# A transformer layer on eight cores: an earlier mask, narrower reciprocals, a later load of V's weights, an earlier output projection and a second norm on one engine

## The diff under test

Five edits. (1) The diagonal block's mask is applied right after the previous head group's two copies, ahead of its reciprocal, product and weight sums. (2) The four heads' denominators are put on four strips of 32 partitions, so that the reciprocal has 128 columns instead of 512; four more small matmuls (`pe_spread`, with the new constant `selh`) spread the reciprocals, and the product reads them from PSUM. A weight sum that falls on a head group's last block goes ahead of the product. (3) Wk is laid out and awaited by quarter, Wv is loaded once the fourth x tile has landed, V runs three tiles behind K, and two more x tiles are asked for ahead of the constants. (4) The first two Wo products of token half 0 run before and after the last denominators are spread; Wo's loads and own-token loads wait for the last tanh instead of the last context. (5) The second norm's five pieces that GpSimd took are VectorE's.

```diff
     sel = np.zeros((128, 128), dtype=np.float32)
     sel[0::32, :] = 1.0
-    wk = np.ascontiguousarray(np.asarray(ins["Wk"], dtype=np.float32).reshape(16, 128, 512).transpose(1, 0, 2))
+    selh = np.zeros((128, 4, 128), dtype=np.float32)
+    selh[[0, 32, 64, 96], [0, 1, 2, 3]] = 1.0
+    wk = np.ascontiguousarray(np.asarray(ins["Wk"], dtype=np.float32).reshape(16, 128, 4, 128).transpose(1, 2, 0, 3))
...
-        sb("L2", "rc_sb", [128, 512], F32)
+        sb("L2", "rc_sb", [128, 128], F32)
+        sb("L2", "selh_sb", [128, 512], F32)
...
+    VLAG = 3
...
     def kv_sp(self, sp):
         s, sb, ap = self.s, self.sb, self.ap
-        sp.dma_start(out=sb["xt0"][:], in_=ap["x_all"][0:128, :]).then_inc(s["xt_ld0"], 16)
-        sp.dma_start(out=sb["xt1"][:], in_=ap["x_all"][128:256, :]).then_inc(s["xt_ld1"], 16)
-        for src, dst in [("ident", "ident_sb"), ("ones", "ones_sb"), ("bd4", "bd4_sb"), ("bd32", "bd32_sb"),
-                         ("rot_pt", "rot_pt_sb"), ("bo_fm", "bo_fm_sb")]:
+        self.load_x(sp, 0)
+        self.load_x(sp, 1)
+        sp.dma_start(out=sb["ident_sb"][:], in_=ap["ident"]).then_inc(s["id_ld"], 16)
+        self.load_x(sp, 2)
+        self.load_x(sp, 3)
+        for src, dst in [("rot_pt", "rot_pt_sb"), ("ones", "ones_sb"), ("bd4", "bd4_sb"), ("bd32", "bd32_sb"),
+                         ("bo_fm", "bo_fm_sb")]:
             sp.dma_start(out=sb[dst][:], in_=ap[src]).then_inc(s["c_ld"], 16)
         self.load_cs(sp, 0)
-        self.load_cs(sp, 1)
-        for t in range(2, self.NT):
-            sp.wait_ge(s["ln_ap"], t - 1)
-            sp.dma_start(out=sb[f"xt{t % 2}"][:],
-                         in_=ap["x_all"][t * 128:(t + 1) * 128, :]).then_inc(s[f"xt_ld{t % 2}"], 16)
+        for t in range(4, self.NT):
+            self.load_x(sp, t)
+            if t == 4:
+                self.load_cs(sp, 1)
             if t >= 8 and t % 4 == 3:
                 self.load_cs(sp, t // 4)
+
+    def load_x(self, sp, t):
+        s = self.s
+        if t >= 2:
+            sp.wait_ge(s["ln_ap"], t - 1)
+        sp.dma_start(out=self.sb[f"xt{t % 2}"][:],
+                     in_=self.ap["x_all"][t * 128:(t + 1) * 128, :]).then_inc(s[f"xt_ld{t % 2}"], 16)
...
-                        in_=ap["wk"][:, i * 2048:(i + 1) * 2048]).then_inc(s["wk_ld"], 16)
+                        in_=ap["wk"][:, i * 2048:(i + 1) * 2048]).then_inc(s[f"wk_ld{i}"], 16)
+        g.wait_ge(s["xt_ld1"], 32)
         for i in range(4):
             g.dma_start(out=sb["wvb"][:, i * 2048:(i + 1) * 2048],
                         in_=ap["wv"][:, i * 2048:(i + 1) * 2048]).then_inc(s["wv_ld"], 16)
...
     def kv_act(self, a):
         s, sb, NT = self.s, self.sb, self.NT
-        for t in range(-6, NT + 1):
+        for t in range(-6, NT + 1 + self.VLAG):
             if 0 <= t + 5 < NT:
                 u = t + 5
                 b = 4 * (u % 2)
...
                 a.activation(out=sb[f"ln1tm{u % 2}"][:], in_=sb[f"xt{u % 2}"][:], func=AF.Identity,
                              scale=sb["lsc"][:, b + 2:b + 3], bias=sb["lsc"][:, b + 3:b + 4]
                              ).then_inc(s["ln_ap"], 1)
-            if t >= 1:
-                a.wait_ge(s["v_mm"], t)
-                a.activation(out=sb["vtm"][:, (t - 1) * 512:t * 512], in_=self.v_bank[(t - 1) % 2],
+            if t > self.VLAG:
+                n = t - 1 - self.VLAG
+                a.wait_ge(s["v_mm"], n + 1)
+                a.activation(out=sb["vtm"][:, n * 512:(n + 1) * 512], in_=self.v_bank[n % 2],
                              func=AF.Copy).then_inc(s["v_ev"], 1)
...
     def kv_pe(self, pe):
         s, sb, NT = self.s, self.sb, self.NT
-        pe.wait_ge(s["c_ld"], 96)
-        for t in range(-4, NT):
+        pe.wait_ge(s["id_ld"], 16)
+        for t in range(-4, NT + self.VLAG):
             ch, g = t // 4, t % 4
             lnfm = sb[f"lnfm{ch % 2}"]
-            if t >= 0:
-                if t == 0:
-                    pe.wait_ge(s["wk_ld"], 64)
+            if 0 <= t < NT:
+                if t < 4:
+                    pe.wait_ge(s[f"wk_ld{t}"], 16)
                 pe.wait_ge(s["tpe0"], 4 * ch + 4)
                 pe.wait_ge(s["tpe1"], 4 * ch + 4)
                 if t >= 2:
                     pe.wait_ge(s["kro_raw"], t - 1)
                 for dc in range(16):
-                    mm = pe.matmul(self.k_bank[t % 2], sb["wkb"][:, dc * 512 + g * 128:dc * 512 + g * 128 + 128],
+                    mm = pe.matmul(self.k_bank[t % 2], sb["wkb"][:, g * 2048 + dc * 128:g * 2048 + dc * 128 + 128],
                                    lnfm[:, dc * 512:(dc + 1) * 512], start=(dc == 0), stop=(dc == 15))
                 mm.then_inc(s["k_mm"], 1)
             if t + 4 < NT:
...
                         tr = pe.transpose(self.tp[j][:, i * 128:(i + 1) * 128],
                                           sb[f"ln1tm{u % 2}"][:, dc * 128:(dc + 1) * 128], sb["ident_sb"][:])
                     tr.then_inc(s[f"tp{j}"], 1)
-            if t >= 0:
+            if t >= self.VLAG:
+                n = t - self.VLAG
+                if n == 0:
+                    pe.wait_ge(s["wv_ld"], 64)
+                if n >= 2:
+                    pe.wait_ge(s["v_ev"], n - 1)
+                for dc in range(16):
+                    mm = pe.matmul(self.v_bank[n % 2], self.lnfm_tile(n)[:, dc, :], sb["wvb"][:, dc * 512:(dc + 1) * 512],
+                                   start=(dc == 0), stop=(dc == 15))
+                mm.then_inc(s["v_mm"], 1)
+            if 0 <= t < NT:
                 if t == 0:
-                    pe.wait_ge(s["wv_ld"], 64)
-                if t >= 2:
-                    pe.wait_ge(s["v_ev"], t - 1)
-                for dc in range(16):
-                    mm = pe.matmul(self.v_bank[t % 2], lnfm[:, dc * 512 + g * 128:dc * 512 + g * 128 + 128],
-                                   sb["wvb"][:, dc * 512:(dc + 1) * 512], start=(dc == 0), stop=(dc == 15))
-                mm.then_inc(s["v_mm"], 1)
+                    pe.wait_ge(s["c_ld"], 80)
...
                 qk(*blocks[m + 1][:3])
             if m >= 2:
+                if m >= 4 and blocks[m - 4][4]:
+                    self.pe_spread(pe, blocks[m - 4][6])
                 self.pe_pv(pe, *blocks[m - 2])
-        self.pe_den(pe, 31)
...
         rows = slice(0, 128) if hg >= 4 else slice(0, 32)
-        pe.matmul(self.bc_bank, sb["sel_sb"][rows, :], sb["den_sb"][rows, :],
-                  start=True, stop=True).then_inc(s["den_bc"], 1)
+        for h in range(4):
+            mm = pe.matmul(self.psS[32 * h:32 * h + 32, 0:128], sb["sel_sb"][rows, 0:32],
+                           sb["den_sb"][rows, h * 128:(h + 1) * 128], start=True, stop=True, skip_group_check=True)
+        mm.then_inc(s["den_bc"], 1)
+
+    def pe_spread(self, pe, hg):
+
+        s, sb = self.s, self.sb
+        pe.wait_ge(s["den_rc"], hg + 1)
+        if hg:
+            pe.wait_ge(s["ctx"], hg)
+        for h in range(4):
+            mm = pe.matmul(self.bc_bank[:, h * 128:(h + 1) * 128], sb["selh_sb"][:, h * 128:(h + 1) * 128],
+                           sb["rc_sb"][:], start=True, stop=True)
+        mm.then_inc(s["rc_bc"], 1)
...
         self.dve_mask(v, 0, 0)
         for k, g, b, first, last, n, hg in self.blocks():
-            if k and b == k:
-                self.dve_mask(v, n, hg)
             if last:
                 v.wait_ge(s["pv"], n + 1)
                 if hg:
...
                 if hg:
                     v.wait_ge(s["ctx"], hg)
                 v.tensor_copy(out=sb["ctx_sb"][:], in_=self.ctx_bank).then_inc(s["ctx_cp"], 1)
-                if hg < 3:
-                    self.dve_mask(v, n + 1, hg + 1)
+                if hg + 1 < 32:
+                    self.dve_mask(v, n + 1 if hg + 1 < 4 else n + 2, hg + 1)
                 v.wait_ge(s["den_bc"], hg + 1)
-                v.reciprocal(sb["rc_sb"][:], self.bc_bank).then_inc(s["den_rc"], 1)
-                v.wait_ge(s["den_rc"], hg + 1)
+                if hg:
+                    v.wait_ge(s["rc_bc"], hg)
+                v.reciprocal(sb["rc_sb"][:], self.psS[:, 0:128]).then_inc(s["den_rc"], 1)
+                if n % 2 == 0 and n // 2 < self.n2:
+                    self.dve_scale_ahead(v, n // 2)
+                v.wait_ge(s["rc_bc"], hg + 1)
                 v.wait_ge(s["ctx_cp"], hg + 1)
                 out = (sb["ctxb"][:].rearrange("p (h n) -> p h n", n=1024)
                        [:, 4 * g:4 * g + 4, k * 128:(k + 1) * 128])
                 v.tensor_tensor(out, sb["ctx_sb"][:].rearrange("p (h q) -> p h q", q=128),
-                                sb["rc_sb"][:].rearrange("p (h q) -> p h q", q=128),
+                                self.bc_bank.rearrange("p (h q) -> p h q", q=128),
                                 ALU.mult).then_inc(s["ctx"], 1)
-            if n % 2 == 0 and n // 2 < self.n2:
+            if n % 2 == 0 and n // 2 < self.n2 and not last:
                 self.dve_scale_ahead(v, n // 2)
...
+    def wo_order(self):
```

(101 more changed lines are left out.)

## What the kernel has to compute

```python
def attn(hidden_states, Wq, Wk, Wv, Wo, bo):        # T=4096, D=2048, H=16, G=4, head size 128
    q, k, v = hidden_states @ Wq, hidden_states @ Wk, hidden_states @ Wv
    q, k = _rope(q), _rope(k)
    k, v = jnp.repeat(k, REP, axis=1), jnp.repeat(v, REP, axis=1)     # REP = 4
    scores = (jnp.einsum('bhtd,bhsd->bhts', q, k) + _alibi(t)[None]) / math.sqrt(DQ)
    scores = 30.0 * jnp.tanh(scores / 30.0)
    scores = jnp.where(causal[None, None], scores, -jnp.inf)
    probs = jax.nn.softmax(scores, axis=-1)
    return jnp.einsum('bhts,bhsd->bhtd', probs, v)... @ Wo + bo

def ffn(x, w_gate_up, w_proj):                      # hidden size 8192
    gate, up = jnp.split(x @ ternary_quant(w_gate_up).T, 2, axis=-1)
    return rms_norm(jax.nn.silu(gate) * up) @ ternary_quant(w_proj).T

x = x + attn(_layernorm(x), ...)                    # x: (2, 4096, 2048) float32
x = x + ffn(_layernorm(x), ...)
```

## Where the time went without the edit

| | before |
|---|---|
| time, median of 3 runs | 2763.12 us (2763.10 to 2766.03) |
| the profiled execution's own time | 2764.76 us |
| its span on the slowest core (core 1) | 2762.9 us |
| spans of the other cores | 2753.4 to 2758.4 us |
| PE, DVE, ACT, POOL busy | 2420.0, 1758.0, 1571.1, 368.3 us |
| granted TensorE clock, mean, core 1 | 0.942 |

### One profiled run, no edit

One profiled execution on the slowest core, in us unless ns is written; L12 is line 12 of the kernel. 1 busy time (PEld: TensorE's weight loads), 2 busy tenths in 40 slices (PEclk: granted clock), 3 DMA queues, 4 the chain that ended last, 5 costly groups with the idle time before them and its releaser, 6 DMA issues.

```text
span 2762.9 us, 39173 instructions; the slowest of 8 cores (2753.4 to 2762.9 us)
## 1 busy us (share of the span) xinstructions
PE 2420.0 (88%) x13508; PEld 1057.5 (38%) x13508; DVE 1758.0 (64%) x2238; ACT 1571.1 (57%) x1264; POOL 368.3 (13%) x438
## 2 busy tenths in 40 slices
PE   1999997656666666799899999999999999999999
PEld 1555442111221222244244444444444444444444
DVE  3777355666666666234877777777777777656564
ACT  2555213356667777844266666666666666646462
POOL 0000000000000000000322322222223222000000
PEclk9999997687888888999899999999999999999999
DMA  7443344222332332177244444444444446555550
GB/s 176 150 150 138 67 73 72 39 42 51 54 61 46 60 65 51 17 165 194 44 72 70 69 69 70 69 70 69 69 70 70 70 71 118 123 107 123 107 115 31
DMA packets 63120, 231.21 MB, mean 84 GB/s; under 512 B 7760, under 2 KB 8144, under 8 KB 58832
## 3 DMA queue, kind: packets, MB, share of 16 engines
q0 software_dynamic: 42624, 155.21, 34.0%
q1 hardware_dynamic: 20304, 73.50, 7.6%
HBM read 367.09 MB, written 16.78 MB: 139 GB/s over the span
## 4 chain that ended last, share of the span: by engine, by line
PE 73%; DVE 10%; issue 8%; ACT 6%; DMA 2%; SPq 1%; DVEq 0%; POOL 0%; ACTq 0%; POOLq 0%
PE pq L1195 23%; PE pq L1259 16%; PE pf4t L1195 6%; PE pq L436 4%; PE pq L568 4%; PE pq L869 4%; DVE rc_sb L757 4%; ACT p4b L735 4%; PE pq L630 3%; DVE part L790 3%; PE pf4t L458 2%; PE pf5t L458 2%; ACT u L724 2%; PE pf7t L1085 2%; PE pf7t L709 2%
## 5 line engine op out<-in xcount | busy, mean ns | idle before, releaser
L1195 PE MATMUL pq<-ln2x,slots 128*128 128x512 bf16 x1968 | 526.6, 383 | 10.9 <-DVE ln2x L984 10.8
L724 ACT ACTIVATE u<-pq 128x2048 f32<-128x2048 f32 (+1 forms) x144 | 249.9, 1735 | 232.1 <-PE pq L635 171.9
L1195 PE MATMUL pq<-ln2x,slotsb 128*128 128x512 bf16 x1280 | 338.7, 379 | 0.0
L1259 PE MATMUL pq<-hn,slots 128*128 128x512 bf16 x1472 | 319.7, 379 | 0.0
L1070 ACT ACTIVATE ab<-slots 128x2048 bf16<-128x2048 bf16 x122 | 232.3, 1904 | 133.7 <-DVE slots L1154 79.5
L1151 DVE TENSOR_TENSOR ab<-ab,sc 128x2048 bf16<-128x2048 bf16 x192 | 278.3, 1449 | 20.7 <-DVE ab L1149 0.9
L1195 PEld LDWEIGHTS pq<-ln2x,slots 128*128 128x128 bf16 x1968 | 189.7, 98 | 231.7 <-issue 28.6
L1318 ACT ACTIVATE sqb<-hn 128x512 bf16<-128x512 bf16 x128 | 80.6, 629 | 319.0 <-DVE hn L1338 224.9
L1149 DVE TENSOR_TENSOR ab<-ab,th 128x2048 bf16<-128x2048 bf16 x192 | 237.5, 1237 | 26.2 <-DVE th L1127 25.9
L735 ACT ACTIVATE p4b<-u 128x2048 bf16<-128x2048 f32 (+1 forms) x144 | 253.3, 1760 | 0.0
L1072 ACT ACTIVATE slots<-slots 128x2048 bf16<-128x2048 bf16 x122 | 233.1, 1910 | 11.7 <-ACT ab L1070 0.7
(11 more groups left out here) (140 smaller groups left out, 3281.0 us busy)
## 6 DMA issues: line engine op xcount, KB each, us to landing
slots<-w POOLq DMA_DIRECT2D x122, 512.0 KB, 5.1
slotsb<-w POOLq DMA_DIRECT2D x70, 512.0 KB, 5.2
xt<-x_all SPq DMA_DIRECT2D x32, 1024.0 KB, 6.0
aw<-w POOLq DMA_DIRECT2D x64, 512.0 KB, 6.2
wqh<-wq POOLq DMA_DIRECT2D x16, 512.0 KB, 6.3
xt_own<-xt_own SPq DMA_DIRECT2D x16, 512.0 KB, 7.5
x1s<-x SPq DMA_DIRECT2D x16, 512.0 KB, 6.9
x1l<-x1s SPq DMA_DIRECT2D x16, 512.0 KB, 6.4
```

The source lines that it names most:

```text
L724: a.activation(out=sb[f"u4{n % 2}"][:, 0:1280 if own[n] else 2048], in_=src, func=AF.Tanh, scale=CS).then_inc(s["tanh"], 1)
L1195: mm = pe.matmul(self.f1_out(m, tc), self.slot(m)[:, dc * 128:(dc + 1) * 128], self.half("ln2x", dc, tc), start=(dc == 0), stop=(dc == 15))
L1259: mm = pe.matmul(self.f2_bank[2 * (d % 2) + tc], w[:, k * 128:(k + 1) * 128], hn[:, hc * OWN + tc * 512:hc * OWN + tc * 512 + 512], start= ...
```

## A guess before measuring

Attention was taken as bound by no engine, with ScalarE idle mostly behind TensorE's wait for the mask. Gains of 160 (attention), 9 (first loads), 7 (Wo hand-over) and 3 (second norm) sum to 179 us, so 2584 us, range 2550 to 2630.

## On the chip

Run time went down by 6.0%.

The changed kernel takes 2596.8 us (2596.78 and 2596.79 us in two executions) against 2763.1 us: a ratio of 0.9395, 95% interval 0.9367 to 0.9422, so 166 us or 6.0% faster. Comparisons here leave out executions in which the cores of one die ran at a lower clock than the others. The profiled execution took 2596.79 us; its slowest core (core 7) has a span of 2594.9 us, the others 2584.4 to 2594.0 us.

The account below looks back on a forecast made before the run.

Parts of the forecast that it names:

- Attention: Attention stage: with the mask ahead of reciprocal, product and weight sum, it loses about 160 us of ScalarE's 232 us idle.
- The reciprocal: VectorE in attention: a reciprocal of a quarter of the columns should cost about 0.85 us instead of 3.37 us.
- The low clock after each stall: TensorE in attention: after each stall for the mask the granted clock is low, so the next scores are slow too.
- ScalarE, forecast to set the pace: Attention: the added spread, about 1 us of TensorE a head group, fits beside ScalarE, which then sets the pace.
- The residue in the short head groups: Attention's first two query groups stay partly bound by VectorE, counted as a residue of 1 to 3 us a head group.
- The first loads: Kernel start: first x tiles wait 31 us on a queue shared with both weights; V's weights later gives 9 us less.
- The hand-over to Wo: From last reciprocal to Wo's first matmul: 4.5 us, and the copy and spread ahead, are filled; 7 us less.
- The second norm: Second norm: subtractions without GpSimd beside them return about 10 us on VectorE, five moved pieces cost 7; 3 us less.
- The way to a slower kernel: Attention: spread waits on VectorE's weight sums, TensorE's clock stays low, attention takes about 800 us; end near 2840 us, chance 0.02.

## Review

### Why the prediction was right

The forecast was 2584 us (2550 to 2630); 2596.8 us was measured. Its sum was 179 us, the result 166 us.

**Attention, forecast 160 us, measured 157.9 us: right, and the cause is shown.** The forecast said that no engine bounds the stage, that TensorE's wait for the mask (163.6 us in 28 head groups) leaves ScalarE without scores, and that the wait exists because the mask is queued behind a reciprocal, a product and often a weight sum on VectorE. The main cause of the measured outcome is the mask's place in VectorE's program order: moving it, and nothing else, made the kernel 145 us faster (2615.0 to 2617.3 us against 2760.4 to 2762.5 us), and leaving the mask out altogether gave the same time (2615.9 to 2619.3 us). TensorE's wait for the mask was 1.0 us in the changed kernel. ScalarE's idle time before tanh fell from 232.1 us to 85.6 us with the move alone and to 74.2 us with the whole change. That forecast and measurement agree to 2 us is partly luck, as the residue below shows.

**The reciprocal, forecast as part of the same 160 us without a price of its own.** With 128 columns it took 0.96 us, where 0.85 us was forecast and 3.36 us was before. Alone, with the mask left behind it, it gave 28 us (2731.0 to 2734.1 us). Between the mask moved alone (2615.0 to 2617.3 us) and the whole change (2596.8 us) lie 18 to 21 us, and 7 to 10 us of them are what the other three edits gave by themselves (2753.05 us against 2760.4 to 2762.5 us); so beside the moved mask the reciprocal, with its spread and the reordered weight sum, is worth 8 to 13 us by times. By the traces it is 12 us: attention's last product with V starts at 1021.2 us with the mask moved alone and at 1007.4 us after the whole change, 13.8 us sooner, and 2.1 us of that come from its earlier start (456.7 and 454.6 us). Its gain and the mask's overlap because both shorten what stands ahead of the mask.

**The low clock after each stall, forecast to go with the stalls: right.** With the mask moved alone the granted clock between 700 and 900 us rose from 0.85 to 0.99. After a stall of 6.05 us the scores' four matmuls took 1.89 us at a granted clock of 0.50 (the low level, 1.2 GHz); at 1.00 (the high one, 2.4 GHz) they take 1.02 us. How the gain splits between the wait and the clock is not separated by any run.

**ScalarE, forecast to set the pace once the stalls are gone: right from the fifth of the eight query groups on.** In the seventh, over a head group of six full blocks and a diagonal one, tanh started at 843.72 and again at 869.23 us in the changed kernel, 25.5 us; ScalarE's own work in it is 6 x (1.88 + 1.90) + 1.24 + 1.26 = 25.2 us. In the fifth a head group took 17.7 us for 17.6 us of such work, in the third 11.1 for 10.1 us, and in the second 12.0 for 6.3 us (from one mask to the next).

**The residue in the short head groups: right in place, wrong in size, and the sum met partly by luck.** The forecast said that the first two query groups stay partly bound by VectorE, counted 1 to 3 us of idle time a head group, and left 72 of the 232 us. 74.2 us were left, and 53.5 of them lie before 600 us. But the eight head groups of the first two query groups hold 44.2 us of waiting for scores (before 533 us), 5.5 us each, and the other 24 about 21 us, under 1 us each; 1 to 3 us in the first eight alone would have left 8 to 24 us. With weight sums that read one of 16 column groups, and so take 0.27 us instead of 3.67 us, the idle time fell to 52.0 us, TensorE's wait for VectorE's copy of the denominators from 25.8 to 6.2 us and the time to 2567.7 and 2568.8 us, so VectorE's queue is a part of the residue, as forecast. The other 52 us were not taken apart.

**The first loads, forecast 9 us, measured 3.1 us: the term that was mis-sized.** The forecast took the third x tile's 31 us wait as the price, and put it down to a queue shared with both weights. The x tiles do not share a queue with them (in the first 62 us the software queue moved 4.19 MB, the size of both weights, and the x tiles went through the hardware queue); what they share is the 16 DMA engines, busy for 0.83 of the first 60 us before and 0.91 after. VectorE's norm statistics of the third to the sixth tile show the loads in the trace after:

```profile
27.56 2.47 DVE L504 BATCH_NORM_STATS2 bst<-xt 128x6 f32<-128x512 f32 x4 [8.34 <-DMA xt<-x_all]
...
31.53 2.47 DVE L504 BATCH_NORM_STATS2 bst<-xt 128x6 f32<-128x512 f32 x4
...
31.86 2.12 POOL L384 DMA_DIRECT2D wvb<-wv  x4 [28.04 <-DMA xt<-x_all]
...
48.50 2.47 DVE L504 BATCH_NORM_STATS2 bst<-xt 128x6 f32<-128x512 f32 x4 [12.86 <-DMA xt<-x_all]
...
57.58 2.47 DVE L504 BATCH_NORM_STATS2 bst<-xt 128x6 f32<-128x512 f32 x4 [5.08 <-DMA xt<-x_all]
...
61.66 4.64 PE L451 MATMUL pq<-lnfm,wkb 128*128 128x512 bf16 x13 [7.11 <-DVE lnfm L516]
```

V's weights are asked for at 31.86 us. The third and fourth came 19 us sooner than before (46.85 and 50.81 us then). But K's first matmul waits for the copy of the fourth transposed tile, and in VectorE's order that copy stands behind the statistics of the sixth; the fifth and sixth tile are now in flight together with V's weights and came at 48.5 and 57.6 us, the sixth 6 us sooner than before (63.53 us). So K began 5.9 us sooner. Their loads took up to 19.5 us from issue to landing, where the median of all 32 is 5.1 us; that V's weights slowed them was read from the traces, not tried. Of the 5.9 us, 3.1 reached attention; where the rest went was not followed.

**The hand-over to Wo, forecast 7 us, measured 3.8 us: mis-sized too.** The chain of waits of the kernel after:

```profile
1006.79 1.02 PE pf4t L703 x4
1007.81 0.33 PE pf5t L706 x4
1008.14 3.56 PE pq L936 x16
```

Wo begins as the last sums end, where 6.8 us lay between them before (1169.16 to 1175.94 us): this gap is gone, as forecast. But the stretch from Wo's first matmul to its last ones grew from 135.8 to 138.8 us. It now holds the denominators' and the spread's matmuls (0.42 + 1.05 us), a wait of 1.1 us for the last context, and 5.6 us instead of 3.5 us of waiting for Wo's weights, 4.7 us in all. Against this stands that Wo's first 14 us ran at a granted clock of 1.00, where it was 0.84 behind the gap before. The forecast counted the gap and not what moves into it.

**The second norm, forecast 3 us, measured 3.0 us: right.** The chain of waits of the kernel after shows two of VectorE's subtractions, which follow each other at 1.40 us, product included:

```profile
1158.08 0.70 DVE wob L1038
1159.48 0.70 DVE wob L1038
```

In the kernel before they took 1.77 us each while GpSimd worked beside them, in step with GpSimd's own 1.53 to 1.71 us, and followed each other at 3.3 to 3.4 us. The Trainium skill, "SBUF — State Buffer", section "SBUF: two separate sides", states that VectorE and GpSimd share a pair of ports by an exclusive lock, so that one waits for the whole of the other's instruction. The trace agrees: 0.70 us alone, 1.77 us beside GpSimd.

**The way to a slower kernel did not occur.** It was that the four new matmuls which spread the reciprocals would wait in every head group on a VectorE busy with sums and keep the clock low. TensorE's spread matmuls show no wait for the reciprocal in the changed kernel (its waits list has none), since the sum stands behind the reciprocal; VectorE waits for the spread instead (85.9 us in attention, 24 times), but the mask is already done by then. The granted clock was 1.00 between 700 and 900 us.

### What to carry to other kernels

Where two engines wait on each other and none is busy, look for one short instruction that another engine waits for and that stands in its own engine's order behind long ones nobody waits for: here 0.62 us of mask behind up to 7.7 us (3.36 + 0.69 + 3.61) cost 145 us over 28 head groups. Move such an instruction to the first point at which its input is ready before making the long ones faster; with the mask moved, cutting the reciprocals by 77 us of VectorE was worth some 12 us. And when a gap is filled with work that had stood in it, count that work where it lands.

### What was not expected of the hardware

Nothing in attention. Two sizes stood out: a reciprocal of 512 columns took 3.36 us and one of 128 columns 0.96 us, while a copy of 512 columns took 0.69 us; and K's first matmul, which needs four tiles, was held by the sixth tile's load.
